# A layer norm in feature halves, moved fillers, and expert loads released behind an attention

## The diff under test

In the feed-forward stage ScalarE copies a value piece and a key piece before it loads the table of the exponential; one value piece moves ahead of a TensorE wait, half of another ahead of the token transposes. The query blocks' low part moves from GpSimd to VectorE, the preparation of the layer norm's factors from before the queries into chunks 3 to 6 of the attention. The last chunk's exponential and clamp are done in two halves, and the bias products stand behind the last value product instead of ahead of it. The layer norm behind the attention works on 128 partitions (64 tokens x two feature halves) of 128 numbers, with statistics exchanged by small copies; the tokens that go to the router are centred there, by the centred parts, before their variance is taken. The products that only keep TensorE running there are four instead of six behind the output product, and none ahead of it. The first four late expert loads wait for the last score product, the next four for the last value product as before.

```diff
-VALUES_AT = {3: (2,), 4: (3,), 6: (4,), 7: (5,), 9: (6,), 10: (7,), 11: (8,)}
+VALUES_AT = {3: (2,), 4: (3,), 5: (4,), 6: (5,), 8: (6,), 9: (7,), 10: (8,)}
-KEEP = 6
+BESIDE = (3, 4, 5, 6)
+KEEP = 4
...
             for i in range(2 * (NB - EARLY)):
-                if i >= NB - EARLY:
-                    sp.wait_ge(pv1_done, NC)
-                elif i:
-                    sp.wait_ge(s1_done, 3 * i - 1)
+                sp.wait_ge(*((s1_done, NC) if i < NB - EARLY else (pv1_done, NC)))
                 load_w1(EARLY + i // 2, i % 2)
...
+            values1_out(2)
+            keys1_high(1)
             act.preload_act_table(ACT.Exp)
-            keys1_high(1)
-            values1_out(2)
...
-                act.activation(p[:CH, c % PSETS], psum[:CH, b:b + 2, 0:KC * QR], ACT.Exp, ...)
+                for r0, r1 in ((0, 2),) if c < NC - 1 else ((0, 1), (1, 2)):
+                    act.activation(p[:CH, c % PSETS, r0:r1], psum[:CH, b + r0:b + r1, 0:KC * QR], ACT.Exp, ...)
...
             keys1(3)
+            values1(4, 0, 1)
             for m in range(2):
                 pe.wait_ge(zq_ready, m + 1)
...
-            values1(4, 0, 1)
+            values1(4, 1, 2)
             pe.wait_ge(w3_ready, 3)
...
-            values1(4, 1, 2)
             keys1(4)
+            values1(5, 0, 1)
             columns_of_tokens(3)
...
-            values1(5)
+            values1(5, 1, 2)
...
             for c in range(NC):
                 if c + 2 < NC:
                     scores1(c + 2)
-                if c == NC - 1:
-                    pe.wait_ge(k1_lo_ready, 2 * NSB)
-                    pe.wait_ge(bv1_ready, 1)
-                    delta([ones[:1, :TP]], lambda c, cols: bo[:1, cols], True, False)
-                    delta([bv1_cols[:, j, :] for j in range(H1 // HR)], lambda c, cols: wo1[:, c, cols], False, False)
                 values1_product(c)
+            pe.wait_ge(k1_lo_ready, 2 * NSB)
+            pe.wait_ge(bv1_ready, 1)
+            delta([ones[:1, :TP]], lambda c, cols: bo[:1, cols], True, False)
+            delta([bv1_cols[:, j, :] for j in range(H1 // HR)], lambda c, cols: wo1[:, c, cols], False, False)
...
-            keep_clock(1, 0, second)
             pe.wait_ge(oc_ready, 1)
...
-            columns_of_tokens(4)
+            pe.wait_ge(xn_ready, 4)
+            pe.transpose(ps[4][:, 0:P], xs[:, :], ident[:, :]).then_inc(xt_done, 1)
...
+            def query_blocks(to, src, o):
+                return dve.tensor_tensor(to[:, o], src[:, o, :].unsqueeze(1).broadcast_to([P, HR, S]),
+                                         eye4[:, :].unsqueeze(2).broadcast_to([P, HR, S]), ALU.mult)
             for o in range(KC):
                 dve.wait_ge(q1_ready, o + 1)
+                query_blocks(qb_hi, q1_hi.bitcast(F32), o).then_inc(qbh_ready, 1)
                 ins = dve.scalar_tensor_tensor(out=q1_lo[:, o, :], ...)
+            ch.link(ins)
+            for o in range(KC):
+                query_blocks(qb_lo, q1_lo, o).then_inc(qbl_ready, 1)
+            keys1_low(4)
...
+                if c in BESIDE:
+                    beside_attention(BESIDE.index(c))
...
-            layer_norm(3, d[:TP, :], rs2[:, 0:1], between=lambda: ch.link(dve.scalar_tensor_tensor(
-                out=d[:TP, :], in0=d[:TP, :], scalar=mv[:, 0:1], in1=gamma[:, :], op0=ALU.subtract, op1=ALU.mult)))
-            ch.link(dve.scalar_tensor_tensor(out=x[:, :], in0=d[:TP, :], scalar=rstd[:, 0:1], in1=x_beta, ...))
-            ch.link(dve.bn_stats(stats[:, :], x[:, :]))
-            ch.link(dve.bn_aggr(mv[:, :], stats[:, :]))
...
-            dve.tensor_scalar(xn[:, :], x[:, :], mv[:, 0:1], None, ALU.subtract).then_inc(xn_ready, 1)
+            def split_statistics(src):
+                ch.link(dve.bn_stats(st2[:, 0:6], src))
+                for to, of in swap:
+                    ins = dve.tensor_copy(st2[to, 6:12], st2[of, 0:6])
+                ch.link(ins)
+                ch.link(dve.bn_aggr(mv2[:, :], st2[:, :]))
+            split_statistics(d[:, :])
+            dve.tensor_scalar(var3[:, :], mv2[:, 1:2], rs2[:, 0:1], 1e-5, ALU.mult, ALU.add).then_inc(var_ready, 1)
+            ch.link(dve.scalar_tensor_tensor(out=d[:, :], in0=d[:, :], scalar=mv2[:, 0:1], in1=gamma[:, :],
+                                             op0=ALU.subtract, op1=ALU.mult, accum_out=dsum[:, 0:1]))
+            for to, of in swap:
+                ins = dve.tensor_copy(dsum[to, 1:2], dsum[of, 0:1])
+            ch.link(ins)
+            ch.link(dve.tensor_scalar(dmean[:, :], dsum[:, 0:1], dsum[:, 1:2], 1.0 / H, ALU.add, ALU.mult))
+            ch.link(dve.tensor_scalar(dc[:, :], d[:, :], dmean[:, 0:1], None, ALU.subtract))
+            dve.wait_ge(rstd_ready, 4)
+            dve.scalar_tensor_tensor(out=xs[:, :], in0=dc[:, :], scalar=rstd3[:, 0:1], in1=xc[:, :],
+                                     op0=ALU.mult, op1=ALU.add).then_inc(xn_ready, 1)
+            dve.wait_ge(xn_ready, 4)
+            split_statistics(xs[:, :])
+            dve.tensor_scalar(var2[:, :], mv2[:, 1:2], 1e-5, None, ALU.add).then_inc(var_ready, 1)
```

More of the change, by code:

```diff
@@ L204, in flamingo_program @@
         q1_lo = at("q1T_lo", KC * S, [KC, S])
-        d = at("e_delta", H, [H])
+        d = at("e_delta", H, [P])
         dc = at("e_delta_numbers", 2 * H, [P])
         fin = at("e_finite", 2 * H + P, [P], I32)
+        xc = at("e_x_beta_centred", 2 * H + 2 * P, [P])
+        xs = at("e_x_centred", 2 * H + 3 * P, [P])
         bv1_cols = at("bv1_cols", 4 * H, [H1 // HR, TP])
@@ L255, in flamingo_program @@
         bv1 = small[:, SMALL["bv1"]]
[L256 to L259, removed]
+        rows = sb("l1_rows", [P, 2 * H + P + 1])
+        bo, beta, gamma = rows[:, 0:H], rows[:TP, H:2 * H], rows[:, 2 * H:2 * H + P]
+        rs_raw = rows[:, 2 * H + P:]
+        rs, rs2 = (sb(n, [P, 1]) for n in ("rs", "rs_squared"))
+        st2, mv2 = sb("split_stats", [P, 12]), sb("split_mv", [P, 2])
+        dsum, dmean = sb("split_sums", [P, 2]), sb("split_mean", [P, 1])
+        var3, rstd3 = sb("delta_var", [P, 1]), sb("delta_rstd", [P, 1])
         rw, rb = small[:, SMALL["router_w"]].rearrange("p (c n) -> p c n", c=KC), small[:, SMALL["router_b"]]
@@ L303, in flamingo_program @@
                 "butterflies_done", "hadamard_done", "zq_ready", "zT_done", "zT_copied", "down_done"))
-        (k1_done, k1_hi_ready, k1_lo_ready, v1_done, v1_copied, ones1_set, q1_done, q1_ready, q1_split, bv1_ready, qbh_ready, qbl_ready,
+        (k1_done, k1_hi_ready, k1_lo_ready, v1_done, v1_copied, ones1_set, q1_done, q1_ready, bv1_ready, qbh_ready, qbl_ready,
          m_ready, s1_done, exp1_done, p1_ready, pv1_done, oc_set, oc_ready,
@@ L307, in flamingo_program @@
             sem("l1_" + n) for n in (
-                "k_done", "k_hi", "k_lo", "v_done", "v_copied", "ones_set", "q_done", "q_ready", "q_split",
+                "k_done", "k_hi", "k_lo", "v_done", "v_copied", "ones_set", "q_done", "q_ready",
                 "bv_ready", "q_blocks_hi", "q_blocks_lo", "mask_ready", "scores_done", "exp_done", "p_ready", "values_done",
@@ L475, in _ @@
             inverse_root(2)
[L476 to L481, removed]
+            pool.wait_ge(var_ready, 4)
+            pool.tensor_tensor(rstd3[:, :], var3[:, :], mhalf[:, 0:1], ALU.pow).then_inc(rstd_ready, 1)
+            pool.wait_ge(var_ready, 5)
             pool.tensor_tensor(root2[:, :], var2[:, :], mhalf[:, 0:1], ALU.pow).then_inc(rstd_ready, 1)
@@ L641, in _ @@
             act.copy(xnT[:, :, 0, :], ps[4][:, 0:KC * TP].rearrange("p (c s) -> p c s", c=KC)).then_inc(xt_copied, 1)
-            keys1_high(4)
             for o in range(KC):
@@ L645, in _ @@
                 act.activation(q1_hi[:, o, :], ps[4 + o][:, 0:S], ACT.Identity, bias=bq1[:, o:o + 1]).then_inc(q1_ready, 1)
+            keys1_high(4)
             values1_out(5)
@@ L654, in _ @@
                 b = 2 * (c % PSETS)
-                act.activation(p[:CH, c % PSETS], psum[:CH, b:b + 2, 0:KC * QR], ACT.Exp,
-                               bias=e_bias[:, c:c + 1], scale=e_scale[:, c:c + 1]).then_inc(exp1_done, 1)
+                for r0, r1 in ((0, 2),) if c < NC - 1 else ((0, 1), (1, 2)):
+                    act.activation(p[:CH, c % PSETS, r0:r1], psum[:CH, b + r0:b + r1, 0:KC * QR], ACT.Exp,
+                                   bias=e_bias[:, c:c + 1], scale=e_scale[:, c:c + 1]).then_inc(exp1_done, 1)
             act.wait_ge(xt_done, 3)
@@ L973, in scores1 @@
                     pe.wait_ge(exp1_done, c - PSETS + 1)
[L974 to L981, removed]
+                passes = [(o, m) for o in range(KC) for m in range(3)]
+                if c == 0:
+                    passes = [(0, 0), (0, 1), (1, 0), (1, 1), (0, 2), (1, 2)]
+                for o, m in passes:
+                    k, qq = ((k1_hi, qb_hi), (k1_lo, qb_hi), (k1_hi, qb_lo))[m]
+                    if c == 0:
+                        pe.wait_ge((qbh_ready, qbh_ready, qbl_ready)[m], o + 1)
+                    for r in range(2):
```

(87 more changed lines are left out.)

## The computation

```python
x = x + tanh(g_xattn[0]) * L0_xattn(layernorm(x), ctx)          # attention one
x = x + tanh(g_ffn[0]) * L0_ffn(layernorm(x))                   # ternary weights, Hadamard transform
x = x + tanh(g_xattn[1]) * L1_xattn(layernorm(x), ctx, mask)    # attention two
x = x + tanh(g_ffn[1]) * L1_ffn(layernorm(x))                   # 32 routed and 2 shared experts

# inside L1_xattn: 16 heads of 16 numbers, 56 tokens, 1500 context columns
probs = softmax(where(attend, clip(q @ k.T / 4, -50, 50), -50))
delta = rs * nan_clean((probs @ v) @ Wo.T + bo)                 # rs = clip(residual_scale, 0, 0.3)
delta = (delta - mean(delta)) / sqrt(var(delta) + 1e-5) * ln_gamma + ln_beta
# inside L1_ffn: gates of the six best experts by softmax(x @ router_w + router_b), then
y = sum_e gate_e * (relu(x @ w1_e + b1_e) @ w2_e + b2_e)        # 256 -> 176 -> 256
```

## Baseline

| what | value |
|---|---|
| median of 3 runs | 194.51 us (194.36 to 195.66) |
| the profiled execution's own time | 193.15 us |
| its span on the slowest core | 191.0 us (188.4 to 191.0 over the cores) |
| TensorE matmul busy | 180.1 us (94% of the span) |
| VectorE busy | 120.0 us (63%) |
| ScalarE busy | 93.0 us (49%) |
| chain that ended last, TensorE's share | 70% |
| chain that ended last, VectorE's share | 12% |
| mean granted TensorE clock | 1.000 on that core |

### One profiled run, no edit

How to read it: one execution, slowest core, us unless ns; L and a number is a source line. 1 busy time by engine, 2 the same in 40 slices (tenths; PEclk the granted TensorE clock), 3 DMA queues, 4 the chain that set the end, 5 groups by cost and what they waited for, 6 DMA issues and landing times.

```text
span 191.0 us, 3662 instructions; the slowest of 8 cores (188.4 to 191.0 us)
## 1 busy us (share of the span) xinstructions
PE 180.1 (94%) x1471; PEld 133.1 (70%) x1471; DVE 120.0 (63%) x321; ACT 93.0 (49%) x143; POOL 41.4 (22%) x47
## 2 busy tenths in 40 slices
PE   7999979989999999999999997999989989999993
PEld 7588755558877898989989776778867644235661
DVE  0577887499979978858732576776533465784202
ACT  3582647098857677757716237335967200111220
POOL 0017987368810430000500100012000002000000
PEclk9999999999999999999999999999999999999999
DMA  6899999200000692989239993076554075000000
GB/s 150 229 278 335 325 316 189 65 2 5 0 0 0 139 284 73 322 249 322 97 101 266 289 325 97 0 188 136 148 185 117 3 188 217 2 3 0 0 3 12
DMA packets 16652, 27.04 MB, mean 142 GB/s; under 512 B 849, under 2 KB 11979, under 8 KB 16252
## 3 DMA queue, kind: packets, MB, share of 16 engines
q1 hardware_dynamic: 16202, 26.49, 47.7%
q10 hardware_dynamic: 434, 0.32, 0.9%
HBM read 26.75 MB, written 0.06 MB: 140 GB/s over the span
## 4 chain that ended last, share of the span: by engine, by line
PE 70%; DVE 12%; ACT 6%; issue 4%; POOL 4%; DMA 2%; DVEq 0%
PE psum L803 10%; PE psum L700 8%; PE psum L1073 6%; PE psum L1048 6%; PE psum L816 5%; PE psum L980 5%; PE psum L750 4%; PE psum L880 4%; PE psum L764 3%; PE psum L991 3%; PE psum L894 2%; DMA w_raw<-in_w_kv 2%; PE psum L833 2%; PE psum L723 2%; PE psum L1059 2%
## 5 line engine op out<-in xcount | busy, mean ns | idle before, releaser
L803 PE MATMUL psum<-probsT,v 125*128 125x224 f32 x96 | 22.7, 363 | 0.1
L453 POOL TENSOR_TENSOR k_r<-k_var,minus_half 125x4 f32<-125x4 f32 x12 | 14.1, 1175 | 20.8 <-DVE k_var L1170 20.7
L803 PEld LDWEIGHTS psum<-probsT,v 125*128 125x128 f32 x96 | 16.3, 190 | 1.7 <-issue 0.9
L750 PE MATMUL psum<-kT_hi_lo,qT_hi 128*112 128x500 f32 x48 | 17.0, 405 | 0.2 <-DVE s_max L1214 0.2
L700 PE MATMUL psum<-w_hi,ctx_hi 128*125 128x512 f32 x40 | 16.9, 423 | 0.0
L580 ACT COPY probsT<-psum 125x448 f32<-125x448 f32 x17 | 9.0, 532 | 15.6 <-PE psum L816 15.5
L1214 DVE CUSTOM_DVE_ANT_0 probs<-psum,mask 112x500 f32<-112x500 f32 x24 | 15.8, 674 | 1.4 <-issue 1.4
L700 PE MATMUL psum<-w_lo,ctx_hi 128*125 128x512 f32 x40 | 15.8, 395 | 0.0
L700 PE MATMUL psum<-w_hi,ctx_lo 128*125 128x512 f32 x40 | 15.8, 395 | 0.0
L442 POOL TENSOR_TENSOR rstd<-var,minus_half 64x1 f32<-64x1 f32 x4 | 2.4, 599 | 58.2 <-DVE var L1104 58.2
L655 ACT ACTIVATE p<-psum,m_exp_bias,m_exp_scale 125x896 f32<-125x896 f32 x12 | 13.0, 1099 | 4.1 <-PE psum L980 4.1
(11 more groups left out here) (226 smaller groups left out, 398.3 us busy)
## 6 DMA issues: line engine op xcount, KB each, us to landing
e_w<-in_e_w SPq DMA_DIRECT2D x10, 512.0 KB, 6.4
e_w<-in_e_w SPq DMA_DIRECT2D x6, 768.0 KB, 12.4
wq<-in_L_Wq SPq DMA_DIRECT2D x1, 2048.0 KB, 15.0
wo<-in_L_Wo SPq DMA_DIRECT2D x4, 512.0 KB, 8.1
e_b<-in_e_b SPq DMA_DIRECT2D x2, 748.0 KB, 8.6
e_w<-in_e_w SPq DMA_DIRECT2D x2, 640.0 KB, 12.5
ctx_raw<-in_ctxT SPq DMA_DIRECT2D x5, 250.0 KB, 8.5
w_raw<-in_w_kv SPq DMA_DIRECT2D x4, 256.0 KB, 6.5
```

The costliest lines, as they stand in the source:

```text
L453: pool.tensor_tensor(r, kvar[:, c % SLOTS, :], mhalf[:CH, 0:NKV], ALU.pow).then_inc(kr_ready, 1)
L750: mm = pe.matmul(ps[m % 3][:TT, 0:SB], qq[:, 2 * u:2 * u + 2, :].rearrange("p h s -> p (h s)"), kT[:, u // 2, part, n * SB:(n + 1) * SB], ...
L803: mm = pe.matmul(ps[6 + gk % 2][:, 0:QG], V[:CH, c, gk * HD:(gk + 1) * HD], pT[:, r % 2, cc, :], start=c == 0, stop=c == NC - 1)
```

## Timing with the edit

Faster: a run takes 4.3% less time than it did.

The changed kernel takes 186.31 us (median of 4 runs, 186.25 to 186.58) against 194.55 us before (194.36 to 195.66): a ratio of 0.957, 95% interval 0.953 to 0.961. That is 8.24 us, where 3.25 us were forecast, and it lies outside the forecast's range.

A forecast was written before the change was run, and what follows sets the result against it. TensorE and the serial VectorE steps it waits for, from second attention through layer norm into expert products, set the end; 0.4 + 1.35 + 1.9 - 0.4 = 3.25 us gained gives 191.3 us, range 189.8 to 193.4 us.

The forecast's parts named there:

- The late loads: Late expert loads, 3.9 MB, all starting near 148 us: all in by 168 us, ahead of need, costing nothing.
- bunched loads come too late for the experts: Contrary case: loads at half rate, fourth and fifth blocks hold TensorE 4 us or more, 195.5 us; slower by over 1% 0.07.
- The table load: Early TensorE idle of 1.07 us: copy ahead of load starts Hadamard about 1 us sooner, half taken back; 0.4 us gained.
- The end of the attention: Last value product about 1.5 us sooner by halves and new order, bias products filling the reciprocals' wait; 1.35 us gained.
- The layer norm: From output product's end to tokens, 5.7 us falls to 3.8 us with the layer norm in halves; 1.9 us gained.
- The late logits: Behind the layer norm, the root for the logits comes about 0.4 us after its product; 0.4 us lost.

## Review

### Why the prediction was wrong

The direction was right, the size was not: 3.25 us were forecast and 8.24 us came. Most of the gain came from three parts that are not the layer norm. The kernel before with only these three (the late expert loads behind attention two, the value products one chunk earlier in the projection stage, the copies ahead of the table load) went from 193.44 to 188.57 us, 4.87 us; all else together, the layer norm in halves among it, gave the 2.18 us down to 186.39 us. These 7.05 us were measured side by side. The rest up to 8.24 us is nearly all that the kernel before read 194.55 us in the first timing and 193.44 us here; its stops vary from core to core, but whether they make all of that stays open.

- **The late loads were priced at nothing: this step failed.** The forecast asked only whether bunched loads come too late for the experts, and there it was right: they landed in 10 to 12 us and no product waited for one. It did not ask what they cost where they were. Beside attention two they hold up TensorE's own next page of instructions, a 16 KB packet on a DMA queue of its own. In the profile TensorE then stands still between two score products without any wait, 0.2 to 1.1 us, on ten cores in two kernels at the same instruction, and goes on 1.31 to 1.53 us after that page's packet has come. With the loads put back beside the attention alone the changed kernel took 187.72 us instead of 186.39 us, and the stops were back; with them moved behind it alone the kernel before fell from 193.15 to 191.36 us, without stops. The stretch from the first value product to the last score product took a median of 13.51 us over the cores before, and 12.61 to 12.62 us on every core of every kernel that loads behind the attention. The stop of 0.90 us stood in the trace of before, as "issue" in the chain of the slowest core. The Trainium skill, "Runtime: NRT & Kernel Launch", section "Instruction fetch mechanics", states that instructions are refilled in blocks of 16 KiB by a DMA queue of the sequencer's own, at a cost that is mostly hidden; the 16 KB packets agree, and beside full DMA engines the cost here was not hidden.
- **The value products of the projection stage had no term at all.** Their line was in the diff, and the forecast passed it over. TensorE waited 2.2 us there for the keys' low part, which VectorE makes; one chunk earlier, the value products fill that wait. With only these put back at their old places the changed kernel took 188.24 us, 1.85 us more.
- **The table load: right mechanism, half the size.** The forecast saw the idle 1.07 us behind the table load and let fillers and query blocks take back all but 0.4 us. With only the old order put back the changed kernel took 187.26 us, 0.87 us more. What was to take it back did not: the first value product of attention two gained a further 0.20 us behind the Hadamard step. These 0.20 us are missing where only the three parts were changed (15.23 us for that stretch, as before), so they belong to the other moves there; the whole diff also reorders the first chunk's score products, and which of them did it was not separated. The Trainium skill, "ScalarE: Activation LUTs", section "What ACT_TABLE_LOAD costs", gives 1283 ns for the load itself; the trace has 1.28 us.
- **The end of the attention: sized too high.** 1.35 us were forecast, the traces show 0.73 us, and 0.21 us of them are already there with the three parts alone. Two half exponentials take 1.34 us and not 1.10 us, the halved clamp 0.40 us, so the last value product ended 0.94 us sooner from the last score product on, not 1.5 us. The bias products do fill the wait for the reciprocals: they are done 0.21 us ahead of its result. But the output product starts 0.25 us behind that result, where it was 0.05 us before: TensorE's program now has its wait for the result at 147.97 us and another wait, long fulfilled, at 148.08 us ahead of the product at 148.19 us.
- **The layer norm: right, and somewhat too high.** 1.9 us were forecast, 1.5 us came; the new chain takes 4.2 us where 3.8 us were reckoned. Its statistics over half the width take 0.30 us, where the whole width took 0.43 us, and each of the four small copies 0.15 to 0.18 us; which of the steps was reckoned too short the forecast does not tell.
- **The late logits: right in size, by luck in part.** 0.4 us were forecast because the root would come late, and 0.42 us are given back there. But the root is there 0.30 us after the router's products on every core, and the logits start 0.63 us after them: what holds them last is VectorE, which puts the tokens together (0.43 us) ahead of the logits. For this the forecast had no term.

On the median core the traces add up to 5.56 us (1.67 + 0.98 + 0.20 + 0.90 + 0.73 + 1.50 - 0.42). The time is that of the slowest core: the stops struck the cores unequally, so the profiled executions, 193.15 and 186.58 us, differ by 6.57 us and the medians by more.

### What to carry to other kernels

Price every line of a diff, also one that only moves numbers in a table, and look for the wait that its place fills. When loads move, ask what they cost where they were, not only whether they come in time where they go.

### What the runs showed of the hardware that was not expected

- TensorE's pages of instructions come one by one while it works: in attention two a 16 KB packet moved about every 4 us, one for 256 of TensorE's rows in the trace (the two stops of core 5 before lie that far apart). Undisturbed, in the changed kernel, the packet ahead of the 1979th row (products, weight loads and waits) started when 1731 to 1798 rows had begun; with the loads put back beside the attention, at 1812 to 1909.
- Between the end of that packet and the next product lay 1.31 to 1.53 us on all ten cores that stopped, and 1.80 to 2.58 us on the eight cores of the changed kernel, where none did.
- The products themselves were not slower beside the loads: the median score product of the high parts took 0.272 us on the slowest core before, and 0.274 us on that of the changed kernel.
